# Attention probabilities transposed in 32x32 blocks by VectorE and exchanged by DMA, instead of transposed by TensorE

### What does this kernel compute?

```python
# x: (2048, 64, 128)
q, k, v, r = x @ Wq, x @ Wk, x @ Wv, x @ Wr
scores = einsum('bme,bne->bmn', q, k)
alphas = softmax(scores, axis=2)
y = relu(r + einsum('bmn,bne->bme', alphas, v))
```

### What does the change do?

- The four TensorE transposes per pair, and VectorE's copy of their result out of PSUM, are taken out. GpSimd writes `p_norm` with the two 32-wide halves of a 64-wide row apart.
- VectorE transposes the whole of `p_norm` in 32 x 32 blocks twice, once into `p_t` and once into `p_off`, each time with an output whose neighbouring elements lie 8 elements (32 bytes) apart.
- The off-diagonal blocks lie on the wrong 32 partitions; four DMAs of 32 KB per pair, from SBUF to SBUF, carry them from `p_off` into `p_t`.
- The attend reads its weights from `p_t` at that same spacing of 8 elements. It is split into two halves that alternate with the two halves of the score matmuls, and the odd row tiles leave it with their two groups of 64 rows exchanged.
- GpSimd exchanges r of the odd tiles (two copies per pair, 64 x 512) in place of v (four copies, 64 x 256).
- The store of a pair is four DMAs of 128 KB in place of one of 512 KB. The residual add of both chunks waits for the whole attend.

```diff
+        ev = sb("ev", [P, R, C, 5, 2, D])
+        p_norm = sb("p_norm", [P, 2, 2, C, T, S])
+        p_off = sb("p_off", [P, 2, 2, S, C * T])
+        p_t = sb("p_t", [P, 2, 2, S, C * T])
...
+            def swap_p(n, r):
+                sp.wait_ge(p_turned, n * 2 + 2)
+                for b in range(2):
+                    for j in range(2):
+                        of, to = b * M + (1 - j) * S, b * M + j * S
+                        sp.dma_start(p_t[to:to + S, r % 2, 1 - j].rearrange("p i g -> p (i g)"),
+                                     p_off[of:of + S, r % 2, j].rearrange("p i g -> p (i g)"))\
+                          .then_inc(p_moved[r], 16)
             def store(n, r):
                 sp.wait_ge(y_ready, n * C + C)
-                sp.dma_start(out_chunks[n], y_out[:, r].rearrange("p c h e d -> p (c h e) d"))\
-                  .then_inc(y_stored[r], 16)
+                for e, of, to in ((0, 0, 0), (0, 1, 1), (1, 0, 1), (1, 1, 0)):
+                    sp.dma_start(out_chunks[n][to * M:(to + 1) * M, e::2],
+                                 y_out[of * M:(of + 1) * M, r, :, :, e].rearrange("p c h d -> p (c h) d"))\
+                      .then_inc(y_stored[r], 16)
             def step(n, k, r):
+                if past(n, 1) and exists(n - 1):
+                    swap_p(n - 1, (r - 1) % R)
...
             def await_attend(n, k, r):
-                pe.wait_ge(pt_copied, n + 1)
-                pe.wait_ge(v_moved, n * 4 + 4)
+                pe.wait_ge(p_moved[r], k * 64 + 64)
...
+            def attend(n, r, second):
+                if second:
+                    pe.wait_ge(att_begun, n * 4 + 4)
+                    pe.sem_inc(att_resumed, 1)
                 for c in range(C):
+                    for e in range(2):
+                        for b in range(2):
+                            h, o, half = b ^ second, b ^ e, slice(b * M, (b + 1) * M)
+                            last = pe.matmul(att_ps[o * M:(o + 1) * M, h, c, e * D:(e + 1) * D],
+                                             p_t[half, r % 2, :, :, c * T + 2 * h + e].rearrange("p j i -> p (j i)"), ev[half, r, c, 1 + 2 * e, h],
+                                             start=True, stop=True)
...
-            def transpose_p(n, r):
-                pe.wait_ge(p_ready, n + 1)
-                for c in range(C):
-                    for h in range(2):
-                        last = pe.transpose(pt_ps[c][:, h], p_norm[:, r % 2, c, 2 * h:2 * h + 2].rearrange("p a b -> p (a b)"),
-                                            ident[:])
...
+                for second in range(2):
+                    if scored:
+                        score(n + 1, (r + 1) % R, second)
+                    if attended:
+                        attend(n - 2, (r - 2) % R, second)
...
-            def copy_pt(n, r):
+            def transpose_p(n, k, r):
+                dve.wait_ge(p_ready, n + 1)
+                if past(n, 2):
+                    dve.wait_ge(p_moved[(r - 2) % R], (k if r >= 2 else k - 1) * 64 + 64)
+                    dve.wait_ge(att_ready, n * 4 - 4)
+                for turned in (p_off, p_t):
+                    dve.transpose(turned[:, r % 2].rearrange("p j i g -> p j g i"),
+                                  p_norm[:, r % 2].rearrange("p j c t i -> p j (c t) i")).then_inc(p_turned, 1)
...
             def add_residual(n, r, c):
-                dve.wait_ge(att_ready if c else att_begun, n * 4 + 4)
+                dve.wait_ge(att_ready, n * 4 + 4)
+                if c == 0:
+                    dve.wait_ge(r_moved, n * 2 + 2)
...
                     add_residual(n - 3, (r - 3) % R, 0)
-                if exists(n - 2):
-                    copy_pt(n - 2, (r - 2) % R)
-                if exists(n - 3):
                     add_residual(n - 3, (r - 3) % R, 1)
+                if past(n, 1) and exists(n - 1):
+                    transpose_p(*at(n, k, r, -1))
...
-            def swap_v(n, r):
+            def swap_r(n, r):
...
+                for o in range(2):
+                    if o:
+                        pool.wait_ge(r_moved, n * 2 + 1)
+                    pool.sem_inc(r_awaited, 1)
+                    pool.tensor_copy(ev[o * M:(o + 1) * M, r, :, 4], ev[(1 - o) * M:(2 - o) * M, r, :, 2])\
+                        .then_inc(r_moved, 1)
```

More of the change, by code:

```diff
@@ L70, in recommender_self_attention @@
         t_sb = sb("t_sb", [P, 2, C, N])
-        ev = sb("ev", [P, R, C, 2, 2, 2, D])
-        v_swapped = sb("v_swapped", [P, R, C, 2, D])
+        ev = sb("ev", [P, R, C, 5, 2, D])
         shifted = sb("shifted", [P, 2, C, T, M])
@@ L77, in recommender_self_attention @@
         row_inv = sb("row_inv", [P, 2, C, T, 1])
-        p_norm = sb("p_norm", [P, 2, C, T, M])
-        p_t = sb("p_t", [P, 2, C, 2, P])
+        p_norm = sb("p_norm", [P, 2, 2, C, T, S])
+        p_off = sb("p_off", [P, 2, 2, S, C * T])
+        p_t = sb("p_t", [P, 2, 2, S, C * T])
         y_pre = sb("y_pre", [P, 2, C, 2, 2 * D])
@@ L84, in recommender_self_attention @@
         prod = ps("prod", [P, 2, 2, 2 * D])
[L87 to L90, removed]
+        s_ps = ps("s_ps", [P, C, 2 * T, M])
+        att_ps = ps("att_ps", [P, 2, C, 2 * D])
         qk_loaded = sem("qk_loaded")
@@ L105, in recommender_self_attention @@
         x_loaded = [sem(f"x_loaded_{s}") for s in range(R)]
-        v_awaited = sem("v_awaited")
-        v_moved = sem("v_moved")
+        p_moved = [sem(f"p_moved_{s}") for s in range(R)]
+        r_awaited = sem("r_awaited")
+        r_moved = sem("r_moved")
         y_stored = [sem(f"y_stored_{s}") for s in range(R)]
@@ L125, in recommender_self_attention @@
         p_ready = sem("p_ready")
-        pt_ready = sem("pt_ready")
-        pt_copied = sem("pt_copied")
+        p_turned = sem("p_turned")
         att_begun = sem("att_begun")
+        att_resumed = sem("att_resumed")
         att_ready = sem("att_ready")
@@ L191, in _ @@
             for s in range(R):
-                sp.wait_ge(y_stored[s], 16 * len(range(s, PAIRS, R)))
+                sp.wait_ge(y_stored[s], 64 * len(range(s, PAIRS, R)))
         @block.tensor
@@ L198, in keep_warm @@
                 for _ in range(n):
-                    pe.matmul(att_ps[0][0][:, 0:P], warm[:], warm[:], start=True, stop=True)
+                    pe.matmul(att_ps[:, 0, 0, 0:P], warm[:], warm[:], start=True, stop=True)
             pe.wait_ge(warm_ready, 1)
@@ L205, in _ @@
             for n in range(2):
-                last = pe.transpose(parts[:, 2, 0, n * D:(n + 1) * D], w_in[:, n, :], ident[:])
+                last = pe.transpose(t_ps[:, 1, n * D:(n + 1) * D], w_in[:, n, :], ident[:])
             last.then_inc(w_t_ready, 1)
@@ L243, in await_score, with score @@
                     pe.wait_ge(shift_ready, n)
-            def score(n, r, second, attended):
+            def score(n, r, second):
                 if second:
                     pe.wait_ge(s_begun, n * 4 + 4)
-                    if attended:
-                        pe.wait_ge(att_begun, n * 4 - 8)
                     pe.sem_inc(s_resumed, 1)
@@ L256, in score @@
                         d, rows = slice(a * M, (a + 1) * M), slice(t * P + b * M, t * P + (b + 1) * M)
-                        last = pe.matmul(s_ps[c][b * M:(b + 1) * M, t], xt[d, r, c, rows], t_sb[d, r % 2, c, rows],
+                        last = pe.matmul(s_ps[b * M:(b + 1) * M, c, t], xt[d, r, c, rows], t_sb[d, r % 2, c, rows],
                                          start=not second and t == 0, stop=bool(second), skip_group_check=True)
@@ L262, in await_attend @@
             def await_attend(n, k, r):
-                pe.wait_ge(pt_copied, n + 1)
-                pe.wait_ge(v_moved, n * 4 + 4)
+                pe.wait_ge(p_moved[r], k * 64 + 64)
                 if past(n, 1):
                     pe.wait_ge(y_added, n * C)
-            def attend(r, scored):
+            def attend(n, r, second):
+                if second:
+                    pe.wait_ge(att_begun, n * 4 + 4)
+                    pe.sem_inc(att_resumed, 1)
                 for c in range(C):
-                    for h in range(2):
[L271 to L278, removed]
@@ L280, in transpose_p @@
-            def transpose_p(n, r):
-                pe.wait_ge(p_ready, n + 1)
-                for c in range(C):
-                    for h in range(2):
-                        last = pe.transpose(pt_ps[c][:, h], p_norm[:, r % 2, c, 2 * h:2 * h + 2].rearrange("p a b -> p (a b)"),
-                                            ident[:])
-                last.then_inc(pt_ready, 1)
+                    for e in range(2):
[4 more added lines that the diff above has]
+                                             start=True, stop=True)
+                            if c == 1:
+                                last.then_inc(att_ready if second else att_begun, 1)
@@ L289, in step @@
             def step(n, k, r):
```

(48 more changed lines are left out.)

### What does the profiler show before the change?

How to read it: one execution, slowest core, us unless ns; L and a number is a source line. 1 busy time by engine, 2 the same in 40 slices (tenths; PEclk the granted TensorE clock), 3 DMA queues, 4 the chain that set the end, 5 groups by cost and what they waited for, 6 DMA issues and landing times.

```text
span 899.9 us, 45682 instructions
## 1 busy us (share of the span) xinstructions
PE 886.2 (98%) x16664; PEld 820.2 (91%) x16664; DVE 675.4 (75%) x1155; ACT 732.4 (81%) x1413; POOL 678.7 (75%) x1030
## 2 busy tenths in 40 slices
PE   8999999999999999999999999999999999999995
PEld 7999999999999999999999999999999999999994
DVE  5677777777777777777777777777777777777774
ACT  6888888887888888788878888887888888788874
POOL 4887777777777777777777777777777777777772
PEclk9999999999999999999999999999999999999999
DMA  9877777767776776777677677767776776777533
GB/s 157 142 156 167 148 147 153 166 140 155 158 153 143 156 167 140 151 155 160 142 155 163 147 147 155 164 140 153 157 156 145 157 163 141 150 158 157 120 94 120
DMA packets 666271, 134.95 MB, mean 150 GB/s; under 512 B 534656, under 2 KB 666240, under 8 KB 666240
## 3 DMA queue, kind: packets, MB, share of 16 engines
q1 hardware_dynamic: 664752, 134.19, 71.3%
q10 hardware_dynamic: 1488, 0.33, 0.2%
HBM read 67.37 MB, written 67.11 MB: 149 GB/s over the span
## 4 chain that ended last, share of the span: by engine, by line
PE 98%; ACT 1%; DVE 0%; POOL 0%; ACTq 0%; issue 0%; DVEq 0%
PE parts L257 16%; PE prod L232 14%; PE prod L237 13%; PE prod L233 13%; PE parts L274 12%; PE parts L285 8%; PE t_ps L219 7%; PE t_ps L221 7%; PE t_ps L220 7%; DVE y_pre L447 0%; POOL xt_lo L493 0%; ACT y_out L363 0%; PE parts L199 0%; ACT L330 0%; ACTq L325 0%
## 5 line engine op out<-in xcount | busy, mean ns | idle before, releaser
L493 POOL TENSOR_TENSOR xt_lo<-xt,xt_hi 128x512 fp32r<-128x512 f32 x255 | 323.8, 1292 | 92.7 <-ACT xt_hi L338 92.7
L232 PE MATMUL prod<-w_hi,xt_hi 128*128 128x256 f32 x1024 | 289.3, 283 | 0.7 <-ACT ev L350 0.7
L233 PE MATMUL prod<-w_lo,xt_hi 128*128 128x256 f32 x1024 | 288.5, 282 | 0.0
L237 PE MATMUL prod<-w_hi,xt_lo 128*128 128x256 f32 x1024 | 288.5, 282 | 0.0
L523 POOL COPY v_swapped<-ev 64x256 f32<-64x256 f32 x512 | 202.8, 396 | 100.1 <-POOL v_swapped L523 63.1
L350 ACT COPY ev<-prod 128x512 f32<-128x512 f32 x512 | 273.0, 588 | 0.9
L344 ACT COPY t_sb<-t_ps 128x512 f32<-128x512 f32 x256 | 150.3, 587 | 150.5 <-PE t_ps L221 149.7
L416 DVE TENSOR_REDUCE row_max<-parts 128x8 f32<-128x512 f32 x128 | 88.6, 692 | 188.0 <-PE parts L257 188.0
L232 PEld LDWEIGHTS prod<-w_hi,xt_hi 128*128 128x128 f32 x1024 | 194.0, 189 | 14.6 <-ACT ev L350 0.9
L233 PEld LDWEIGHTS prod<-w_lo,xt_hi 128*128 128x128 f32 x1024 | 194.3, 190 | 9.4
L237 PEld LDWEIGHTS prod<-w_hi,xt_lo 128*128 128x128 f32 x1024 | 194.5, 190 | 0.0
(11 more groups left out here) (34 smaller groups left out, 982.1 us busy)
## 6 DMA issues: line engine op xcount, KB each, us to landing
out_dram<-y_out SPq DMA_DIRECT2D x128, 512.0 KB, 3.5
x_in<-in_r_x_dram SPq DMA_DIRECT2D x508, 128.0 KB, 2.7
x_in<-in_r_x_dram SPq DMA_DIRECT2D x6, 64.0 KB, 2.7
x_in<-in_r_x_dram ACTq DMA_DIRECT2D x2, 64.0 KB, 2.6
w_in<-in_L_rec_Wk_dram ACTq DMA_DIRECT2D x1, 64.0 KB, 2.0
w_in<-in_L_rec_Wq_dram SPq DMA_DIRECT2D x1, 64.0 KB, 2.3
w_in<-in_L_rec_Wr_dram ACTq DMA_DIRECT2D x1, 64.0 KB, 2.8
w_in<-in_L_rec_Wv_dram ACTq DMA_DIRECT2D x1, 64.0 KB, 3.0
```

Source lines behind the costliest of these rows:

```text
L232: pe.matmul(prod[:, h, e], xh, w_hi[:], start=True, stop=False)
L233: pe.matmul(prod[:, h, e], xh, w_lo[:], start=False, stop=False)
L237: last = pe.matmul(prod[:, h, e], xl, w_hi[:], start=False, stop=True)
L493: pool.tensor_tensor(xt_lo[:, r, c], xt[:, r, c], xt_hi[:, r, c], ALU.subtract).then_inc(xt_lo_ready, 1)
```

### How long did it take before?

| what | before |
|---|---|
| time, median of 3 runs (us) | 901.04 (900.51 to 902.23) |
| profiled execution, its own time (us) | 901.68 |
| span of the profile (us) | 899.9 |
| TensorE matmul, busy (us, share of the span) | 886.2 (98%) |
| VectorE, busy | 675.4 (75%) |
| ScalarE, busy | 732.4 (81%) |
| GpSimd, busy | 678.7 (75%) |
| mean DMA rate (GB/s) | 150 |
| granted TensorE clock, mean of the span | 0.998 of full speed |

### Faster or slower?

The edit cost 27.1% of the run time.

The kernel became slower: 1145.42 us (1144.14 to 1147.28) against 901.31 us, a ratio of 1.271 (95% interval 1.2686 to 1.2733).

The account below looks back on a forecast made before the run. The prediction took TensorE to bound every step, with VectorE nearly a second bound after the change. 901 us less 62 for the removed transposes, plus 9 for waits, gave 848 us, 8 times in 10 between 828 and 895.

Parts of the forecast that it names:

- 9 for waits: Between TensorE and VectorE, both full after the change: 5 to 10 us charged for waits, 9 in the sum.
- TensorE bounds every step, and the transposes are on its path: TensorE is the whole chain of waits; removing the transposes of p saves 0.41 to 0.56 us a step, 52 to 71 us.
- the 8% of the chain: Share of TensorE's chain of waits put down to the transposes of p: 72 us, or 0.56 us a pair.
- Nothing is added to TensorE unless its weights, 32 bytes apart, load more slowly: The attend on TensorE keeps its number and shape of matmuls; slower weight loads were the only exception, with no size given.
- VectorE's run grows from 5.44 to 6.14 us and just fits: VectorE drops a 0.60 us copy, takes two transposes (1.30 us); fits a 6.2 to 6.3 us step, nearly a second bound.
- The way to a slower end that was named: VectorE's writes 32 bytes apart double transposes from 0.65 to 1.3 us each; VectorE needs 7.4 us a step, about 950 us.
- The slower end, given 17%: The outcome that the changed kernel is slower than the 901 us kernel before: chance 0.17.
- The exchange adds 16.8 MB to a queue that is busy for 71%, in large packets, so its delay stays hidden: Exchange DMAs land in about 3 us, p is turned over a step early; delay hidden except a few us at the end.

### Why was the prediction wrong?

The forecast was 848 us, 901 less 62 for TensorE's transposes plus 9 for waits; measured were 1145.42. The main cause is the time that SyncE's queue needs to issue DMAs. The change raised the issues from 5 to 12 a step (four for the exchange, four for the store in place of one, and the four loads as before), the queue issues one after the other, and 12 of them took 8.77 us where a step had taken 6.86 us. The kernel before, with only its store split in four and four idle DMAs of 1 KB added, took 1142.69 us, against 1145.42 us of the changed kernel; the changed kernel with the store back in one DMA took 897.07 us, and with the store in four parts but without the exchange's DMAs 881.35 us. So of the 297 us above the forecast, 264 went with the exchange's four issues (1145.42 less 881.35).

- **TensorE bounds every step, and the transposes are on its path.** Right for the kernel before. Their removal was put at 52 to 71 us, 0.41 to 0.56 us a step. In the changed kernel without the exchange's DMAs, with the store in one and with p written in runs of neighbouring elements, TensorE was again 98% of the chain that ended last, and 41.7 us were gained (901.17 to 859.47). From the first score half to the projection the step fell by 0.38 us (2.43 to 2.05). So the 0.41 us read from the timeline was close, and the 8% of the chain, from which the 71 us came, was too large.
- **Nothing is added to TensorE unless its weights, 32 bytes apart, load more slowly.** They did: 211 ns a load against 133 (208 against 134 in two kernels with a granted clock of 0.994), and 0.19 us a step, half of what the removal gave. The sum had nothing for it.
- **VectorE's run grows from 5.44 to 6.14 us and just fits.** The term was mis-sized: the two transposes with widely spaced writes took 1.22 and 1.19 us (1.07 and 1.01 from one start to the next), not 0.65, and the run 6.87 us. With each 32 elements written side by side they took 0.70 and 0.67 us. The step that the run had to fit into was read as 6.75 us and was 6.86. The way to a slower end that was named, transposes of 1.3 us each and 950 us, thus came true in part, but it was worth little: with those transposes the kernel took 881 and 897 us with eight and nine issues on SyncE. The slower end, given 17%, came by a way that was not on the list. The Trainium skill, "Advanced Engine Details and Errata", SBUF Cachelines, says that accesses which go to a different 16-byte line each time pay a penalty. The trace agrees at the one spacing that was tried, 32 bytes: 1.22 us against 0.70 on VectorE's writes, 208 ns against 134 on TensorE's weight loads.
- **The exchange adds 16.8 MB to a queue that is busy for 71%, in large packets, so its delay stays hidden.** This is the step that failed. The 71% is the time of the DMA engines, and there was indeed room: they are busy for 67.5% after the change. What was full was the queue that starts the transfers: the prediction never counted issues, so their time stood in the sum at nothing. The trace of before had the number: SyncE waited 386.2 us for VectorE to free the buffers of x and 47.8 us for rows to store, of 899.9, so its 5 issues a step kept it for 466 / 128 = 3.6 us, 0.73 us each with what lies between them; 12 of them are 8.7 us a step, or 1118 us. The transfer itself landed in 1.8 us, sooner than the 3 us assumed, and p was ready in time, as assumed: SyncE waited for it for only 6.8 us in all. TensorE's 173.6 us of waiting for the exchange came from its late issue.
- **That the limit is the queue and not the DMAs themselves** is shown by the same 12 DMAs with the store issued from ScalarE: 1046.06 us, 99 us less. The rest of the loss stayed, because ScalarE stood still for about 2.3 us a step while it issued them. The Trainium skill, "DMA: Bandwidth & Descriptors", Issuing engines are not separate DMA queues, says that issuing from several engines saves only the issuing queue's time, "which is usually small relative to the DMA itself". The trace agrees that it is the smaller part: an issue took 0.42 to 0.63 us (medians), from its start to the landing 1.8 to 2.8 us passed. But twelve transfers of that length shared a step of 8.77 us, so transfers overlap, and the issues of a queue did not: their sum was the loss.

What stays open is what an issue's time is made of. It does not follow the bytes: a load of 128 KB took 0.42 us, a part of the store of the same size 0.63, an exchange of 32 KB or an idle DMA of 1 KB 0.59, and the store of 512 KB in the kernel before 0.44. Issuing from GpSimd was not tried, nor was another order of the issues in SyncE's queue.

### What carries over to other kernels?

Count the DMA issues of each queue in a step, multiply by what an issue takes in the trace with the gaps between issues, and hold that beside the step, before looking at bytes: a queue that waits for half the time is one that can take about twice its issues and no more. In the eight kernels here, the span less SyncE's waits, divided by its issues, came to 0.72 to 0.78 us an issue; nine a step already filled a step of 6.8 to 6.9 us. Splitting one transfer into four costs three issues more even when no byte is added. When work is moved off a full engine, look at every queue that the replacement uses, and at the spacing of its innermost accesses.

### What did the runs show of the hardware?

- An issue held SyncE's queue for 0.42 us (load of 128 KB), 0.59 us (exchange of 32 KB, idle DMA of 1 KB), 0.63 us (store part of 128 KB) or 0.44 us (store of 512 KB in the kernel before), so not by its size. It could grow: with the store issued from ScalarE the median load issue on SyncE was 0.66 us, and behind a store of 512 KB four exchange issues took 3.0 to 3.1 us in place of 2.48, one of them 1.27 us.
- Issuing on ScalarE's queue stopped the engine: one issue ran beside an activation (406.78 to 407.41 and 407.07 to 407.75), and then the engine stood idle for 2.27 us before its casts, behind three more issues.
- VectorE's 32 x 32 block transpose of 128 x 512 took 0.67 to 0.70 us with runs of 32 neighbouring elements and about 1.2 us (1.11 to 1.22 in the means) with elements 32 bytes apart; a weight load of 64 x 64 took 134 and 208 ns at a mean granted clock of 0.994.
- The mean granted TensorE clock was 0.933 of full speed in the changed kernel and 0.990 in the kernel before with seven issues more, at nearly the same time of 1145 and 1143 us, so the clock did not set the time.
